# A top-256 threshold found digit by digit instead of by ranks, with the light layer moved ahead of the routing

### What does this kernel compute?

```python
light_out = ffn(x, gamma_light, w1_light, b1_light, w2_light, b2_light)   # 256 -> 128 -> 256, all rows
s = einsum('bnd,d->bn', x, routing_token)
b = -relu(s)
for _ in range(50):
    a = EPS * log(8) - EPS * logsumexp((s + b) / EPS, axis=-1)
    b = -relu(s + a)
scores = exp((s + a + b) / EPS)
sel_scores, sel_idx = top_k(scores, 256)                                  # 256 of 1,024 rows
heavy = ffn(x[sel_idx], gamma_heavy, w1_heavy, b1_heavy, w2_heavy, b2_heavy) * sel_scores
x = x + tanh(g) * (light_out + scatter(heavy, sel_idx))
# second attention, from the context alone:
k = context @ Wk.T + bk
v = context @ Wv.T + bv
```

### Which lines change?

The comparisons, the rank sums and their buffers go. Each sequence's logits are broadcast to 32 partitions instead of 128, so that partition 32b + c holds sequence b and candidate c. The distance of each logit below the sequence's largest is a non-negative float, whose bits order like an integer. Seven rounds each fix five of its bits (the last round one): VectorE counts in two halves how many distances reach the partition's candidate, GpSimd turns the counts into a flag, TensorE adds the flags of the 32 candidates, ScalarE copies the sum out of PSUM, and VectorE shifts it in as the next digit. The counts stand between the iterations, two for each round. The limit is then the found distance, and the flags are taken from distances clamped as the scores are.

Light chunks 0 to 4 run back to back ahead of the iterations, with two pairs of PSUM banks for their output; nothing of the light network is left between the iterations, and the four pairs of table loads there go. The second attention's keys and values are evacuated by ScalarE, with the keys' bias and mask folded into one operation, and GpSimd adds the values' bias and applies their mask; their matmuls start ahead of the first attention's last output projection. The gate weights are loaded early instead of after the counting.

```diff
+ROUNDS = 7
+DIGIT_SHIFT = [26, 21, 16, 11, 6, 1, 0]
...
-        POOL_TILES = 22
         ROUTE_BLOCKS = [12, 12, 12, 14]
         assert sum(ROUTE_BLOCKS) == ROUTE_ITERS
-        COUNT_AT = {(0, 4): [8], (0, 5): [9], (0, 10): [10], (0, 11): [11, 22, 23],
-                    (1, 4): [12], (1, 5): [24], (1, 10): [13], (1, 11): [14, 15, 25],
-                    (2, 4): [16], (2, 5): [26, 27], (2, 10): [17], (2, 11): [18, 19, 28],
-                    (3, 4): [29], (3, 5): [20], (3, 10): [30], (3, 11): [31], (3, 12): [21]}
+        BELOW_AT = {(0, 3): 0, (0, 4): 1}
+        COUNT_AT = {(0, 6): (0, 0), (0, 7): (0, 1), (1, 1): (1, 0), (1, 2): (1, 1), (1, 6): (2, 0), (1, 7): (2, 1),
+                    (2, 1): (3, 0), (2, 2): (3, 1), (2, 6): (4, 0), (2, 7): (4, 1), (3, 1): (5, 0), (3, 2): (5, 1),
+                    (3, 6): (6, 0), (3, 7): (6, 1)}
+        DIGIT_AT = {(0, 9): 0, (1, 4): 1, (1, 9): 2, (2, 4): 3, (2, 9): 4, (3, 4): 5, (3, 9): 6}
         iters_before = [sum(ROUTE_BLOCKS[:n]) for n in range(5)]
         route_sum, route_best = DB[0:TILES, 0:1], DB[0:TILES, 8:16]
-        route_T, route_count = DB[0:TILES, P:2 * P], DB[32:32 + TILES, 2 * P:3 * P]
+        route_T = DB[0:TILES, P:2 * P]
+        digit_ps, top_ps, limit_ps = YB[:, 0:1], YB[:, 8:9], YB[0:TILES, 16:17]
+        light_banks = [[S0, S1] if n not in (1, 3) else [M1, YB] for n in range(CHUNKS)]
+        light_last = [None, None, 0, 1, 2, 4, 5, 6]
...
-                if b == 2:
-                    sp.wait_ge(S[0]["pv"], 2 * CHUNKS)
-                sp.dma_start(logit_rows[b], logit_list[b].rearrange("p t -> (p t)").partition_broadcast(P)).then_inc(rows_in[b], 16)
+                sp.dma_start(logit_rows[32 * b:32 * b + 32, :],
+                             logit_list[b].rearrange("p t -> (p t)").partition_broadcast(32)).then_inc(rows_in, 16)
...
-            def compare(first, last):
-
-                for n in range(first, last):
-                    if n % 8 == 0:
-                        pool.wait_ge(rows_in[n // 8], 16)
-                    if n == 5:
-                        pool.wait_ge(S[0]["hT_ps"], CHUNKS)
-                    if n >= 7:
-                        pool.wait_ge(counted, n - 6)
-                    pool.tensor_scalar(larger16[n % 7].rearrange("q (t p) -> q t p", t=8),
-                                       logit_rows[n // 8].rearrange("q (p t) -> q t p", t=8),
-                                       logit[:, n:n + 1], None, ALU.is_lt).then_inc(compared, 1)
-
+            def values():
+
+                flat_mask = pair_mask.rearrange("p h d -> p (h d)")
+                for b in range(BATCH):
+                    pool.wait_ge(v_copied, b + 1)
+                    step.did(pool.tensor_tensor(v_all[:, b, :], v_all[:, b, :], v_bias[:, :], ALU.add))
+                    step.settle()
+                    pool.tensor_tensor(v_all[:, b, :], v_all[:, b, :], flat_mask, ALU.mult).then_inc(S[1]["v_sb"], 1)
+
+            def find_digit(n):
+
+                pool.wait_ge(counted, 2 * n + 2)
+                pool.tensor_scalar(fits[:, :], above_count[:, 0:1], above_count[:, 1:2], TOKENS - ROUTED + 0.5,
+                                   ALU.add, ALU.is_gt).then_inc(fits_ready, 1)
...
-                compare(7, POOL_TILES)
+                values()
+                for n in range(ROUNDS):
+                    find_digit(n)
                 gather(0)
...
+                    if l == 0 and c == 1:
+                        pool.wait_ge(route_in, 48)
+                        for m in range(KH):
+                            for i in range(2):
+                                ins = pool.tensor_tensor(key_bias[:, 2 * m + i:2 * m + i + 1], qkv_bias[:, 2 + m:3 + m],
+                                                         head_mask[:, i, 0:1], ALU.mult)
+                        ins.then_inc(set_ready, 1)
                 scales(CHUNKS - 2)
-                if l == 0:
-                    compare(6, 7)
...
+            def keys_values():
+
+                s = S[1]
+                act.wait_ge(set_ready, 7)
+                for m in range(KH):
+                    act.wait_ge(s["k_ps"], m + 1)
+                    for i in range(2):
+                        ins = act.activation(k_diag[:, m, :].rearrange("p (b h k) -> p b h k", b=BATCH, h=2)[:, :, i, :],
+                                             score[m][:, 0:BATCH * KEYS].rearrange("p (b k) -> p b k", b=BATCH), ACT.Identity,
+                                             bias=key_bias[:, 2 * m + i:2 * m + i + 1], scale=head_mask[:, i, 0:1])
+                    ins.then_inc(s["k_sb"], 1)
+                for b in range(BATCH):
+                    act.wait_ge(s["v_ps"], b + 1)
+                    act.activation(v_all[:, b, :], mid[b % 2][:, 0:DIM], ACT.Copy).then_inc(v_copied, 1)
+
+            def move_digit(n):
+                act.wait_ge(digit_sums, n + 1)
+                act.activation(digit[:, :], digit_ps, ACT.Copy).then_inc(digit_ready, 1)
+
             def ffn0():
+                keys_values()
                 keys16(S[1])
                 act.preload_act_table_set("gelu_and_others")
                 light_evac(0)
-                light_gelu(0)
-                light_evac(1)
+                for n in range(5):
+                    light_gelu(n)
+                    light_evac(n + 1)
                 act.preload_act_table_set("natural_log_exp_and_others")
                 route_exp(0)
                 for n in range(len(ROUTE_BLOCKS)):
-                    act.preload_act_table_set("gelu_and_others")
-                    light_gelu(n + 1)
-                    light_evac(n + 2)
-                    act.preload_act_table_set("natural_log_exp_and_others")
+                    for i in ((0,), (1, 2), (3, 4), (5, 6))[n]:
+                        move_digit(i)
                     route_log(n)
                     if n + 1 < len(ROUTE_BLOCKS):
...
-            def compare(k, half):
-
-                tile, part = POOL_TILES + k, slice(4 * half, 4 * half + 4)
+            def logits_below(half):
+
                 if half == 0:
-                    dve.wait_ge(rows_in[tile // 8], 16)
-                    if k >= 6:
-                        dve.wait_ge(counted_dve, k - 5)
-                dve.tensor_scalar(larger_dve[k % 6].rearrange("q (t p) -> q t p", t=8)[:, part, :],
-                                  logit_rows[tile // 8].rearrange("q (p t) -> q t p", t=8)[:, part, :],
-                                  logit[:, tile:tile + 1], None, ALU.is_lt).then_inc(compared_dve, 1)
+                    dve.wait_ge(rows_in, 16 * BATCH)
+                    dve.wait_ge(spread, 1)
+                cols = slice(512 * half, 512 * half + 512)
+                step.did(dve.tensor_scalar(logit_below[:, cols], logit_rows[:, cols], top_ps, -1.0, ALU.subtract, ALU.mult))
+
+            def take_digit(n):
+
+                dve.wait_ge(digit_ready, n + 1)
+                if n + 1 < ROUNDS:
+                    step.did(dve.tensor_scalar(found[:, n:n + 1], digit[:, :], DIGIT_SHIFT[n], None, ALU.logical_shift_left))
+                else:
+                    step.did(dve.tensor_scalar(found[:, n:n + 1], digit[:, :], 4, None, ALU.logical_shift_right))
+                step.settle()
+                if n:
+                    ins = step.did(dve.tensor_tensor(found[:, n:n + 1], found[:, n:n + 1], found[:, n - 1:n], ALU.bitwise_or))
+                    step.settle()
+                if n + 1 < ROUNDS:
+                    step.did(dve.tensor_tensor(candidate[:, n + 1:n + 2], found[:, n:n + 1], digit_bits.bitcast(U32)[:, n + 1:n + 2],
+                                               ALU.bitwise_or))
+                else:
+                    dve.sem_inc(found_ready, 1)
+
+            def count_reached(n, half):
+
+                if half == 0:
+                    if n:
+                        take_digit(n - 1)
+                    step.settle()
+                reach = digit_bits[:, 0:1] if n == 0 else candidate.bitcast(F32)[:, n:n + 1]
+                dve.scalar_tensor_tensor(out=below_flag[half], in0=logit_below[:, 512 * half:512 * half + 512], scalar=reach,
+                                         in1=ones_row[:, :], op0=ALU.is_ge, op1=ALU.mult,
+                                         accum_out=above_count[:, half:half + 1]).then_inc(counted, 1)
 
             def pick_limit():
 
                 dve.tensor_scalar(args[:, 0:P], logitT[:, :], minus_a[:, :], 0.0, ALU.subtract, ALU.min).then_inc(score_arg, 1)
-                dve.wait_ge(score_arg, 1)
-                step.did(dve.tensor_scalar(keyT[:, :], args[:, 0:P], 1.0 / ROUTE_EPS, LOG_TINY, ALU.mult, ALU.max))
-                dve.wait_ge(counted, POOL_TILES)
-                dve.wait_ge(counted_dve, TILES - POOL_TILES)
-                step.did(dve.tensor_scalar(largerT[:, :], route_count, ROUTED - 0.5, 1e4, ALU.is_gt, ALU.mult))
-                step.settle()
-                step.did(dve.tensor_tensor(largerT[:, :], largerT[:, :], keyT[:, :], ALU.add))
```

(182 more changed lines are left out.)

51 lines of the change are left out of this document (22 added, 29 removed).

### What did one profiled run look like?

One profiled execution on the slowest core, in us unless ns is written; L12 is line 12 of the kernel. 1 busy time (PEld: TensorE's weight loads), 2 busy tenths in 40 slices (PEclk: granted clock), 3 DMA queues, 4 the chain that ended last, 5 costly groups with the idle time before them and its releaser, 6 DMA issues.

```text
span 823.1 us, 11994 instructions
## 1 busy us (share of the span) xinstructions
PE 640.3 (78%) x3651; PEld 357.5 (43%) x3653; DVE 561.4 (68%) x1761; ACT 411.1 (50%) x903; POOL 331.8 (40%) x364
## 2 busy tenths in 40 slices
PE   4689999886767899986889899858667777777772
PEld 3234444344544457863524344335234434443431
DVE  3544887877688673333256675654399999999993
ACT  3465666340323232244467575514766666666652
POOL 2110333555599911221102221230056655555554
PEclk9879999996799899998989999998798888888885
DMA  8460020202200011222200000000000010010101
GB/s 296 198 206 1 1 78 1 77 1 77 77 1 0 1 39 33 77 65 65 64 1 2 1 2 1 1 0 1 0 1 1 0 51 0 17 35 0 51 0 51
DMA packets 24745, 32.44 MB, mean 39 GB/s; under 512 B 1630, under 2 KB 22518, under 8 KB 24438
## 3 DMA queue, kind: packets, MB, share of 16 engines
q1 hardware_dynamic: 23044, 28.73, 10.6%
q0 software_dynamic: 768, 2.10, 0.8%
q10 hardware_dynamic: 882, 0.97, 0.4%
HBM read 18.14 MB, written 13.65 MB: 39 GB/s over the span
## 4 chain that ended last, share of the span: by engine, by line
PE 40%; POOL 20%; issue 18%; DVE 14%; ACT 4%; POOLq 1%; DMA 1%; SPq 0%; ACTq 0%; DVEq 0%
PE bank L1376 7%; POOL arena L499 5%; DVE max L890 5%; PE bank L1419 4%; PE bank L1457 4%; PE bank L1664 3%; PE bank L1653 3%; PE bank L1436 3%; POOL x L492 3%; POOL arena L506 3%; POOL gate_all L429 3%; POOL larger L429 3%; PE bank L1440 2%; PE bank L1370 2%; PE bank L1766 2%
## 5 line engine op out<-in xcount | busy, mean ns | idle before, releaser
L890 DVE TENSOR_REDUCE max<-bank 128x8 bf16<-128x512 f32 x128 | 79.4, 682 | 83.1 <-PE bank L1391 58.0
L1235 DVE MAX8 arena<-arena 128x8 f32<-128x256 f32 x256 | 95.1, 411 | 12.6 <-ACT arena L766 8.6
L1239 DVE MATCH_REPLACE8 arena<-arena 128x256 f32<-128x256 f32 x256 | 102.7, 405 | 0.0
L391 POOL TENSOR_SCALAR var_eps<-mean_var 128x4 f32<-128x4 f32 x16 | 4.3, 267 | 183.3 <-DVE mean_var L880 183.3
L1376 PE MATMUL bank<-arena,kvqo 128*128 128x512 f32 x128 | 67.5, 658 | 12.2 <-ACT arena L590 12.2
L499 POOL TENSOR_TENSOR arena<-arena 128x512 f32<-128x512 f32 x32 | 40.6, 1269 | 89.5 <-ACT arena L784 89.5
L1457 PE MATMUL bank<-kvqo,arena 128*128 128x256 f32 x256 | 69.0, 400 | 4.2 <-DVE arena L900 4.2
L1808 PE MATMUL bank<-gate_all,arena 128*128 128x256 f32 x128 | 47.5, 506 | 19.8 <-ACT arena L777 19.8
L1795 PE MATMUL bank<-gate_all,arena 128*128 128x256 f32 x128 | 39.5, 436 | 23.8 <-ACT arena L790 23.5
L614 ACT ACTIVATE arena<-bank 128x512 f32<-128x512 f32 x64 | 33.0, 601 | 45.7 <-PE bank L1422 36.9
L1457 PEld LDWEIGHTS bank<-kvqo,arena 128*128 128x128 f32 x256 | 45.3, 198 | 17.9 <-DVE arena L900 6.8
(11 more groups left out here) (227 smaller groups left out, 1506.8 us busy)
## 6 DMA issues: line engine op xcount, KB each, us to landing
rows_back<-normed SPq DMA_DIRECT2D x4, 1024.0 KB, 8.5
rows_norm<-normed SPq DMA_DIRECT2D x8, 512.0 KB, 5.3
normed<-rows_back SPq DMA_DIRECT2D x4, 1024.0 KB, 5.4
out<-x SPq DMA_DIRECT2D x4, 1024.0 KB, 4.4
x<-in_x SPq DMA_DIRECT2D x1, 3072.0 KB, 20.8
heavy_w<-in_heavy_w SPq DMA_DIRECT2D x1, 2048.0 KB, 11.5
big<-logit_list SPq DMA_DIRECT2D x4, 512.0 KB, 4.3
x<-in_x SPq DMA_DIRECT2D x2, 512.0 KB, 8.4
```

What stands on the lines that cost most here:

```text
L890: dve.tensor_reduce(max16[:, :, slot0:slot0 + 2], quad[i][:, :].rearrange("p (t h k) -> p t h k", t=CHUNK_TILES, h=2), AX_X, ALU.max).then ...
L1235: dve.max(top8[:, r, br, :], cols).then_inc(top_step, 1)
L1239: dve.match_replace(cols, top8[:, r, br, :], cols, FOUND).then_inc(top_step, 1)
```

### How fast was the old version?

| What | Value |
|---|---|
| Time, median of three runs | 833.14 us (828.88 to 833.83) |
| The profiled execution, its time and its span | 824.87 us, 823.1 us |
| Busy: TensorE, VectorE, ScalarE, GpSimd | 640.3, 561.4, 411.1, 331.8 us |
| 190 to 215 us (end of the attention): TensorE, VectorE, GpSimd busy; granted clock | 18.33, 18.25, 10.52 us of 25; 0.64 |
| 230 to 260 us (iterations): the same | 23.16, 24.65, 30.00 us of 30; 0.94 |
| 260 to 280 us (iterations) | 13.39, 15.77, 20.00 us of 20; 1.00 |
| 280 to 297 us (last iterations, the limit) | 16.48, 9.98, 7.53 us of 17; 0.80 |
| 297 to 318 us (rows chosen, light chunks 5 to 7) | 19.09, 15.10, 5.28 us of 21; 1.00 |
| Last rows of x written by the attention; first and last partial sum begun; final scores asked for (line 1031) | 205.13 us; 229.24 us, 293.98 us; 295.23 us |

### Faster or slower?

The edit saved 2.3% of the run time.

The changed kernel takes 811.01 us (median of 10 runs, 806.73 to 819.96), the kernel before 829.72 us beside it (10 runs, 826.23 to 838.86): 18.7 us less. The ratio, 0.9768 with a 95% interval of 0.973 to 0.9807, leaves out slow executions, such as the two longest of the changed kernel (819.67 and 819.96 us). So it is faster by 2.3%, and not clearly by more than 2%. The profiled execution took 809.58 us, its span 807.8 us.

What follows compares the result with a forecast made beforehand. VectorE, held up by GpSimd's comparisons, bounds it before routing; both engines side by side during it. Rows 6 us earlier, iterations 13 later, loop ending near 294 as before, limit 1 gained, clock 1 or 2 back: 831 us, 821 to 841.

Steps and rivals of the forecast that it cites:

- The last rows of x: Before the routing: with no GpSimd comparisons holding up VectorE, these come about 6 us earlier, at roughly 199 us.
- The light chunks could not start with the rows: Ahead of the iterations: ScalarE's copies, bf16 keys, table load and chunk evacuation put the first hidden product near 208 us.
- Five dense chunks: Ahead of the iterations: 6 us each, 30 for five, plus 3 for the low clock; iterations begin near 242 us.
- The loop: Routing iterations: 35 us for 50, plus relevels 6, counts 7 and digits 4; ends near 294 us, as before.
- The 0.70 us of an iteration: In the routing loop: the length of one undisturbed iteration, giving 35 us for 50.
- a count: In the routing loop: fourteen counts over 512 elements, at 0.8 us each, add 7 us beyond the gap.
- setting the level anew after a block: In the routing loop: done three times, 2 us each, adding 6 us.
- The shorter choice of the limit: After the loop: choosing the limit becomes shorter and gives 1 us.
- TensorE was to come out of the loop at the low clock: Behind the loop: left with tiny products, TensorE may be at the low clock and take 1 or 2 us back.

### Why was the prediction wrong?

The forecast was 831 us from a base of 833.14, a gain of about 2 us, and within 1% as the likeliest case; the kernel became 18.7 us faster. Faster by over 1% was given 0.30. The steps of the forecast by themselves come to 833 or 834 us; where its last 2 or 3 us come from it does not say.

The main cause of the measured gain is that GpSimd's rank comparisons no longer run beside the attention, where they held up VectorE: with seven comparisons that nobody uses added to the changed kernel at the places of the old ones, its time rose from 811.01 to 821.94 us, 10.9 of the 18.7. The second cause is that the keys and values of the second attention left VectorE: with them put back there, their matmuls behind the last output projection, the kernel took 819.54 us, 8.5 more (6.6 when each is set against the kernel before as it ran beside it). The two were not undone together. With the ranks alone left out of the kernel before, the time was 807.27 us, 0.9705 of before, so their absence is enough for all of the gain without the rest of the change (that kernel finds no threshold and selects other rows). While a comparison ran, a scaling of VectorE that takes 0.41 us took up to 2.2, and a dot product 2.1 instead of 0.48. The Trainium skill, "SBUF — State Buffer", section "Who interferes with whom", says that VectorE and GpSimd share a pair of ports for such operations and that the later one is blocked until the other has finished. The trace agrees that VectorE is held up, but not for the whole instruction: a comparison lasted 3.85 us and the longest hold-up of a scaling or a dot product was 1.8 us.

- The last rows of x were to come 6 us earlier. Right in mechanism, half of the size: they came 12.1 us earlier. The forecast does not show its sum, but the scalings and dot products that took longer from 181 us on come to 6.7 us, and those of the two chunks before, from 141 us on, to another 7.5, which it left out. The seven unused comparisons by themselves put these rows back by 10.5 us. Another 1.5 us were there before the first comparison began (at 141 us); in one stretch before it, 60 to 70 us, the granted clock was 0.73 before and 0.90 after, and why is open.
- The light chunks could not start with the rows; their first hidden product was to come 9 us after them. This step failed. It came 2.9 us after (195.84 against 192.98), because TensorE had made the products of the second attention's values before the last rows were added, and ScalarE had copied the last of them by 192.2 us. The forecast put no gain on the move of keys and values. With it undone the first hidden product came 10.3 us after the rows (203.67 against 193.34).
- Five dense chunks were to take 33 us (34 by the times given, near 208 to near 242). Nearly right: 36.6 us to the first iteration, with 1.81 us of waiting for ScalarE between chunks that the sum left out.
- The loop was to take 52 us. It took 46.9 from its first iteration to the final scores. The 0.70 us of an iteration were right. Its other terms were too large: a count adds 0.24 us to an iteration and not 0.5, since part of it falls into the 0.35 us in which VectorE waits for TensorE; setting the level anew after a block adds 1.5 us and not 2.
- The shorter choice of the limit was to give 1 us. Right: from the final scores to the finished flags 2.0 us instead of 3.1.
- TensorE was to come out of the loop at the low clock and take 1 or 2 us back. Right in mechanism, and larger: in the loop its granted clock was 0.54 (before 0.92), the first hidden products after it took 3.78 us instead of 1.98, and of a lead of 17.0 us at the finished flags 12.7 were left at the first heavy product.

So the final scores came 14.7 us earlier than forecast (279.3 us against near 294): 6.0 by the rows, 6.1 by the first hidden product, 5.1 by the loop, less 2.6 by the dense chunks. TensorE's clock behind the loop took back about 3 us more than forecast, and the base was 3.4 us too high: beside the changed kernel the kernel before took 829.72 us. The rest of the miss lies behind the first heavy product and is not located.

What the forecast did not see is what the sums of the ranks had done for TensorE. Without comparisons and sums, and with the light chunks at their old places, the loop took 64.7 us, as long as before, though VectorE was no longer held up; TensorE's granted clock in it was 0.57. With the products that summed the ranks kept, reading a constant, the clock was 1.00, the loop took 47.0 us and the kernel 791.97 us. So 17.7 us of the loop were lost to the clock in these two executions; the medians differ by 15.3 us. The Trainium skill, "TensorE: Matmul & The Clock Gate", section "What's actually happening", has it that the low clock is the default and that activity lifts it; the two loops agree, 0.57 without the sums and 1.00 with them. The changed kernel avoids slow light chunks in the loop by running them in front, mostly at 2.4 GHz (granted 0.91 from 193 to 232 us), but they add 22 us ahead of the loop: with four of them put back between the iterations the time was 812.61 us, no different. What the changed kernel would take with its clock held up was not tried.

### What carries over to other kernels?

When an operation of one engine is removed, look in the trace at every operation of the other engine that started while it ran, not only at the stretch in which the chain of waits names it. Their lengths against their own median gave 14.2 us here, of which 10.5 us arrived at the end of the attention. Before small matmuls are taken out of a stretch, ask what they did for TensorE's clock; a stretch that got lighter and no shorter shows it in the granted clock. And where a dense stretch is moved ahead, price what its first operation waits for (here the keys and values, 7.8 us at the first hidden product) with the same care as the stretch itself.

### What did the runs show of the hardware that was not expected?

- 256 matmuls with a moving operand of 128x128 bf16, whose results are worthless, made a kernel faster, 807.27 to 791.97 us: in the loop TensorE was busy for 52.07 of 65 us at a granted clock of 0.57 without them, and for 44.53 of 47 us at 1.00 with them. In the kernel before it was busy for 50.48 of 65 us at 0.92. So the busy time of a profile, which grows as the clock falls, has to be read beside the clock.
- A comparison on GpSimd costs time even when nobody waits for it: seven of about 3.85 us each put the end of the attention back by 10.5 us, through the operations of VectorE that started while they ran.
